# Moving three pieces of VectorE work in a three-layer attention kernel

**Profiler page.** The page is one execution under the profiler, slowest core; times in us unless marked ns, Lnnn a source line. Parts: engine busy times, 40 slices in busy tenths (PEclk is TensorE's granted clock), DMA queues, the critical chain, the costliest instruction groups (busy, mean ns, idle before and its releaser), DMA issues.

```text
span 250.0 us, 8784 instructions; the slowest of 8 cores (249.3 to 250.0 us)
## 1 busy us (share of the span) xinstructions
PE 239.2 (96%) x3820; PEld 221.8 (89%) x3820; DVE 175.9 (70%) x366; ACT 155.5 (62%) x273; POOL 87.1 (35%) x94
## 2 busy tenths in 40 slices
PE   7899999999999899999999999998999999999991
PEld 7888999999998899999999999997998998988880
DVE  2877597487569837856774981679489477778976
ACT  3567976787577566757656784736825915924381
POOL 2148727628422640642133240215133223031342
PEclk9988888888888888888888888889999999999998
DMA  6588061052024000000000000000000000000001
GB/s 147 128 247 226 5 138 37 1 153 62 3 68 106 3 3 0 3 3 4 1 5 0 3 3 3 0 3 3 3 3 4 0 3 0 4 3 21 3 13 54
DMA packets 5768, 9.16 MB, mean 37 GB/s; under 512 B 1473, under 2 KB 3521, under 8 KB 5730
## 3 DMA queue, kind: packets, MB, share of 16 engines
q1 hardware_dynamic: 5730, 8.60, 13.3%
HBM read 8.07 MB, written 0.52 MB: 34 GB/s over the span
## 4 chain that ended last, share of the span: by engine, by line
PE 85%; DVE 11%; issue 1%; ACT 1%; POOL 0%; DVEq 0%; POOLq 0%
PE ps_ring L254 15%; PE ps_ring L256 13%; PE ps_ring L255 13%; PE ps_ring L697 10%; PE ps_ring L629 7%; PE ps_o L660 6%; PE ps_s L603 6%; PE ps_ring L563 3%; PE ps_s L618 3%; PE ps_o L680 2%; DVE ot_lo L996 2%; PE ps_o L515 2%; PE ps_ring L539 2%; DVE ssum L1096 1%; PE ps_ring L532 1%
## 5 line engine op out<-in xcount | busy, mean ns | idle before, releaser
L1208 POOL TENSOR_TENSOR prob<-prob,ssum 128x1024 f32<-128x1024 f32 (+1 forms) x24 | 38.8, 1620 | 88.1 <-DVE ssum L1098 88.1
L811 ACT ACTIVATE qk<-ps_ring 128x512 f32<-128x512 f32 (+1 forms) x66 | 39.2, 595 | 22.0 <-PE ps_ring L256 22.0
L811 ACT ACTIVATE vt<-ps_ring 128x512 f32<-128x512 f32 x48 | 27.9, 597 | 6.0 <-PE ps_ring L256 5.7
L1084 DVE TENSOR_REDUCE smax<-ps_s 128x16 f32<-128x1024 f32 (+1 forms) x24 | 25.0, 1042 | 9.2 <-PE ps_s L603 7.1
L1096 DVE TENSOR_REDUCE ssum<-prob 128x16 f32<-128x1024 f32 (+1 forms) x24 | 24.7, 1030 | 5.0 <-ACT prob L841 4.9
L841 ACT ACTIVATE prob<-prob 128x1024 f32<-128x1024 f32 (+1 forms) x24 | 21.9, 914 | 9.8 <-DVE prob L1091 9.7
L1091 DVE TENSOR_TENSOR prob<-ps_s,smax 128x1024 f32<-128x1024 f32 (+1 forms) x24 | 25.1, 1045 | 0.7
L629 PE MATMUL ps_ring<-ident,prob 128*128 128x128 f32 x160 | 24.0, 296 | 0.0
L996 DVE TENSOR_TENSOR ot_lo<-ps_o,ot_hi 128x512 fp32r<-128x512 f32 x32 | 20.5, 682 | 4.3 <-ACT ot_hi L811 4.2
L660 PEld LDWEIGHTS ps_o<-pt,vt 64*64 64x64 f32 x1024 | 18.4, 149 | 4.7 <-issue 3.6
L811 ACT ACTIVATE ot_hi<-ps_o 128x512 fp32r<-128x512 f32 x32 | 17.3, 593 | 7.6 <-PE ps_o L660 7.3
(11 more groups left out here) (147 smaller groups left out, 684.2 us busy)
## 6 DMA issues: line engine op xcount, KB each, us to landing
wo_raw<-in_wo SPq DMA_DIRECT2D x2, 512.0 KB, 6.8
raw_a<-in_wqk SPq DMA_DIRECT2D x3, 256.0 KB, 5.7
raw_a<-in_wv SPq DMA_DIRECT2D x1, 512.0 KB, 5.6
raw_b<-in_wq SPq DMA_DIRECT2D x1, 512.0 KB, 6.3
raw_a<-in_wq SPq DMA_DIRECT2D x1, 512.0 KB, 4.3
raw_b<-in_w_geglu SPq DMA_DIRECT2D x1, 512.0 KB, 3.8
raw_b<-in_wo SPq DMA_DIRECT2D x1, 512.0 KB, 6.8
kt<-in_ctx SPq DMA_DIRECT2D x1, 384.0 KB, 5.6
```

The source lines that it names most:

```text
L811: return act.activation(dst, src, ACT.Copy)
L1208: pool.tensor_tensor(p, p, ssum[:, u % 2, 0:a.heads].unsqueeze(2).to_broadcast([P, a.heads, SEQ]), ALU.mult).then_inc(prob_ready, 1)
```

**Starting point.**

- median of 3 runs: 252.04 us (251.89 to 253.18)
- the profiled execution: 251.79 us; span of its slowest core 250.0 us (all cores 249.3 to 250.0)
- TensorE busy: 239.2 us, 96% of the span
- VectorE busy: 175.9 us, 70%
- ScalarE busy: 155.5 us, 62%
- GpSimd busy: 87.1 us, 35%
- chain that ended last: TensorE 85%, VectorE 11%, issue 1%, ScalarE 1%

**Task.**

```python
def cross_attention(x, ctx, wq, wk, wv, wo, bo):          # 16 heads of 64
    sim = einsum('bihd,bjhd->bhij', q, k) * DH ** -0.5
    return (softmax(sim) @ v) @ wo.T + bo
def geglu_ffn(x, w_geglu, b_geglu, w_ffout, b_ffout):
    h, gate = split(x @ w_geglu.T + b_geglu)
    return (h * gelu(gate)) @ w_ffout.T + b_ffout

x = cross_attention(LN1(x), LN1(x), ...) + x              # self
x = cross_attention(LN2(x), context, ...) + x             # cross
x = geglu_ffn(LN3(x), ...) + x
# last: 8 heads of 128, keys and values of the context, masked
score = where(mask != 0, Q @ K.T / sqrt(128), -inf)
out = softmax(score) @ V @ Wo + x
return (out - mean(out)) * rsqrt(var(out) + eps) * gamma + beta
```

**Modification.** Three pieces of VectorE work get another place; all the arithmetic stays.

1. `mask_rows` is cut in two. The first two operations (the mask row of the keys, and the flags of the keys) stay at step 3, quarter 0. The reduction of the flags and the four small operations on the row constants come at step 5, quarter 0.
2. At quarter 1 of steps 8 and 9, the scaling of the normed feed-forward rows runs ahead of the sums, and the remainder (`lo`) right behind them. Before, both ran after the sums and after the copy of one query bank.
3. `scale_out` of group 2 (the last group but one) runs at step 12, quarter 1, ahead of the last group's additions, and no longer at quarter 3, between the last group's statistics and its own finishing.

```diff
@@ norm_slots
-    return ((ready, 3), (ready + 1, 1)) if ready < LAST_STEP else ((ready, 1), (ready + 1, 3))
+    return ((ready, 3), (ready + 1, 1)) if ready < LAST_STEP else ((ready, 1), (ready + 1, 1))
@@ VectorE
-            def low(use):
+            def scale_rows(use):
+                ps, m = head_parts(use)[0], normed(use)
+                if m == 0:
+                    dve.wait_ge(self_loaded[0], 16)
+                ring_filled(dve, use)
+                scale, shift = scale_shift(m)
+                dve.tensor_scalar(ps, ps, scale, shift, ALU.mult, ALU.add).then_inc(scaled, 1)
+
+            def low(use, soon=False):
...
-                if m == 0:
-                    dve.wait_ge(self_loaded[0], 16)
-                ring_filled(dve, use)
-                scale, shift = scale_shift(m)
-                dve.tensor_scalar(ps, ps, scale, shift, ALU.mult, ALU.add).then_inc(scaled, 1)
+                if not soon:
+                    scale_rows(use)
...
-            def mask_rows():
+            def mask_keys():
                 dve.wait_ge(mask_loaded, 48)
                 dve.wait_ge(ctx_loaded, 16)
                 dve.tensor_scalar(kt[CD:CD + 1, :], mask_i, 0.0, MASKED, ALU.is_equal, ALU.mult).then_inc(mask_step, 1)
                 dve.tensor_scalar(has_key[:], mask_h, 0.0, None, ALU.not_equal).then_inc(mask_step, 1)
+
+            def mask_rows():
                 dve.wait_ge(mask_step, 2)
                 dve.tensor_reduce(any_key[:], has_key[:], AX_X, ALU.max).then_inc(mask_step, 1)
...
                         ffn = s == 3 and f is not None
+
+                        soon = [("ffn_head", f)] if s == 1 and f is not None and attn(v) is LAST else []
+                        for use in soon:
+                            scale_rows(use)
                         if not ffn:
                             for w in scored(v, s - 1):
                                 sums(w)
+                        for use in soon:
+                            low(use, True)
...
-                            elif use[0] in ("head", "ffn_head"):
+                            elif use[0] in ("head", "ffn_head") and use not in soon:
                                 low(use)
...
                     if (v, s) == (3, 0):
+                        mask_keys()
+                    if (v, s) == (5, 0):
                         mask_rows()
```

**Estimate beforehand.** The prediction took TensorE to bound the kernel with short stalls on VectorE, and VectorE alone at the very end. Gains of 0.35 (mask), 0.4 (feed-forward rows) and 0.4 (tail) sum to 1.15 us: 250.9 us, range 250.1 to 251.8.

**After the run.** Change in run time: -0.57%.

| | before | after |
|---|---|---|
| time, median | 251.96 us (251.76 to 253.18, 6 runs) | 250.53 us (250.31 to 250.80, 6 runs) |
| ratio, 95% interval | | 0.9943 (0.9921 to 0.9966) |
| span of the eight cores | 249.3 to 250.0 us | 248.1 to 249.0 us |

The kernel became 1.43 us faster.

The account below looks back on a forecast made before the run.

Parts of the forecast that it names:

- within 0.5%: Whole kernel: a time within 0.5% of the kernel before, chance 0.53; faster by over 0.5% had 0.43, slower 0.04.
- The stall at step 3: Mask, step 3: TensorE's projection waits for remainders behind the seven-operation chain; moving five operations (1.50 us) removes 0.63 us.
- The loss at step 5: Mask, step 5: the five operations end the remainders 0.92 us later, the projection has 0.64 us spare; TensorE loses about 0.28.
- The net of the mask: Mask, steps 3 and 5 together: a net gain of 0.35 us.
- The feed-forward rows at step 8: Step 8: TensorE's wait for the scaled rows' remainder goes once they are scaled before the sums; gain 0.4 us.
- The same move at step 9: Step 9: VectorE would wait for the rows, moving sums later but hardly anything TensorE needs; gain 0.
- The tail: Kernel's end: the last group but one's scaling (0.59 us) moves into VectorE's idle 0.76 us; gain 0.4 us.
- the floor that the prediction named: Kernel's end: behind the moved scaling the last root sets a floor, so 0.4 us was taken of 0.59.
- The strongest way to be slower: Step 5 loses 0.9 us in full, step 9 another 0.9, stalls at steps 3 and 8 become other waits: 253.4 us.

**Why the prediction was right, and where its steps were off.**

The change made the kernel 1.43 us faster (251.96 to 250.53 us); the prediction said 250.9, with a range of 250.1 to 251.8 that holds the result. Its mechanism, three short waits on VectorE that a better order removes, is what the traces show, but it gave "within 0.5%" the larger chance, and the result lies at 0.57%.

**The main cause is the mask's work at step 3.** Five operations of 1.50 us stood on VectorE ahead of the remainders (the low parts of the attention result) that TensorE's output projection waits for, and TensorE lost 0.92 us there at a granted clock of 0.81. With them at step 5, that stretch of the trace shrank from 32.61 to 31.69 us, and the step that took them in grew by 0.23. With only this part changed, the kernel took 251.22 us against 251.85, 0.63 us less, the largest of the three pieces.

- *The stall at step 3, put at 0.63 us: mechanism right, size too small by 0.29.* The prediction read TensorE's idle time, 4.00 less 3.37 us in a window. A matmul's shown duration (0.30 us) is longer than the pitch at which matmuls follow each other (0.13), so the idle time shown begins too late by 0.17 us, and the first matmul behind the stall holds its successor for 0.11 us more. The distance from start to start, less the pitch, with the slow restart added, gives 0.92 us.
- *The loss at step 5, put at 0.28 us: 0.23 measured, in part by luck.* The prediction took the remainders to end 0.92 us later (1.50 us of work less VectorE's idle 0.58) and the projection to have 0.64 us to spare. Against the last query matmul the remainders ended 0.67 us later (0.51 us before its start in the kernel before, 0.16 after it in the changed one). The projection started 0.10 us behind them, 0.13 us late, and restarted slower by 0.09.
- *The net of the mask, put at 0.35 us: 0.69 in the traces, 0.63 with that part alone.* This is the term that was mis-sized most, and the stall at step 3 is why.
- *The feed-forward rows at step 8, put at 0.4 us: right, 0.46 in the traces.* With only this part changed the kernel took 251.37 us, 0.48 less. TensorE's wait of 0.38 us for the remainder of the scaled rows is again under-read in the same way: from the start of the scores to the gate matmuls it was 1.54 us and became 1.09.
- *The same move at step 9, put at 0: right.* VectorE idles 1.51 us there for the rows to arrive, and the stretch over steps 8 to 11 took 41.78 us against 41.76, since TensorE did not wait for what moved behind it: its gate matmuls start 1.08 us after the scores do, before and after.
- *The tail, put at 0.4 us: a little less, 0.33 in the traces and 0.31 with that part alone.* The moved scaling takes 0.61 us in a gap of VectorE and delays nothing there; of the 0.59 us freed between the last statistics and the last rows, 0.25 went into a wait for GpSimd's root, the floor that the prediction named but sized by no row; that its 0.4 came near is partly luck.
- *The strongest way to be slower, that step 5 would be charged 0.9 us in full,* did not come true, since VectorE's idle time and the projection's slack there took all but 0.23. It was near, though: with all seven mask operations at step 5 and the rest changed as here, the kernel took 253.01 us, slower than before. The five cost 0.23 us there, the two more 1.51 us of stall and 1.28 us of a lower TensorE clock.

Shown are thus the three parts' worth where TensorE's granted clock is 0.81 through the steps of the mask, by each alone and by the traces, and that the charge depends on the place of the work: taking the last two mask operations away from step 3 as well gave nothing there (31.69 us both times). The prediction read all its rows of the mask at that clock and did not say that they hang on it: at full clock the mask's cut gained 1.09 us at step 3 and lost 1.02 at step 5 (last section). Not tried was a place for the five operations without any loss.

**What to carry to other kernels.**

Price a stall of TensorE by the distance between the starts of the two matmuls around it, less their pitch, and look at the first matmul behind it; the idle time shown was 0.64 us here, the loss 0.92. The same 1.50 us of work on an engine that is 70% busy cost 0.92 us in one place and 0.23 in another, so look in each place for what waits behind it and for the idle time ahead of that, and at the clock at which it will run. At the end of a chain, ask which other engine's result sets the floor once the work in front of it is gone.

**What the runs showed of the hardware that was not expected.**

A stall of TensorE can cost far more than its length. With all seven mask operations at step 5, TensorE idled 1.46 us and lost 1.73 us by it; its granted clock then went from 0.81 to 0.50, the 1.2 GHz level, and of the 3.01 us lost there in all 1.28 were due to the clock. The Trainium skill's page "TensorE: Matmul & The Clock Gate" (Part 1: The HAM clock gate) says that an idle or cold TensorE runs at 1.2 GHz; the granted 0.50 agrees. The stall of 0.64 us at step 3 of the kernel before left the clock at 0.81.

It does not happen every time. With only the tail's scaling moved, in a trace at full clock (granted 1.00), TensorE waited 1.5 us at step 3 on core 0 and 1.4 us on core 7, and only core 7 was clocked down. The windows of core 7 first, then those of core 0 (granted clock third from the end):

```profile
75.00:77.00 2.00, 1.30 (x6) 1.30 (x7) 1.97 (x4) 0.00 (x0) 2.00 (x2) 0.72 0.00 0
77.00:79.00 2.00, 2.00 (x11) 2.00 (x11) 1.54 (x3) 0.93 (x1) 0.74 (x1) 0.50 0.00 0
```

```profile
75.00:77.00 2.00, 1.23 (x10) 1.23 (x11) 1.97 (x4) 0.08 (x1) 2.00 (x2) 1.00 0.00 0
77.00:79.00 2.00, 2.00 (x19) 2.00 (x19) 1.62 (x3) 0.86 (x1) 0.82 (x1) 1.00 0.03 8
```

Core 7 took 31.28 us for the stretch from the first score maximum of step 3 to the second of step 4, the median core 29.75. The length of the stall does not decide it: from start to start all eight cores stood 1.72 to 1.75 us there. With all seven mask operations at step 5, six cores had the full clock and stood 2.57 to 2.58 us at that step; three of them then fell to 0.50 (33.41 to 33.62 us for the stretch) and three stayed at 1.00 (32.08 us). What decides it, these runs do not show.

What a move of VectorE's work is worth also depends on TensorE's clock. In the traces at full clock, the cut of the mask took 1.09 us from the stretch of step 3 (29.75 us as the median core of the trace with only the tail moved, 28.66 with only the mask cut) and added 1.02 at step 5 (29.56 to 30.58). At a granted clock of 0.81 the same two numbers were 0.92 and 0.23. A faster TensorE reaches the projection earlier and waits longer for the same VectorE work: from the last query matmul to the projection, start to start, it was 1.73 us at step 3 in place of 0.94, and 1.07 at step 5 after the move in place of 0.26. So at full clock the mask's cut gains almost nothing, 0.07 us on the medians.

At full clock the weights of the cross-attention also set a floor at step 3. With only the mask cut, the stretch took 28.22 to 29.27 us by core, and its gain 0.48 to 1.53 us. On core 7, the slowest there, ScalarE's copy of those weights waited 1.48 us for their transfer, and TensorE waited 0.96 us for the remainders that come behind that copy:

```profile
72.71 0.63 ACT L811 ACTIVATE w_self_hi<-raw_b 128x512 fp32r<-128x512 f32 x1 [1.48 <-DMA raw_b<-in_wo]
...
75.20 0.38 PE L697 MATMUL ps_ring<-ot_hi,wo_self_lo 128*128 128x256 f32 x1 [0.96 <-DVE ot_lo L996]
```

On core 0 the copy waited 0.15 us, and the stretch took 28.22.
